# Row pairs read one row lower: two band products per channel in the first spatial convolution of a two-layer metaformer

## The edit

The staged plane of a channel gets two more slots, one before the 28 row pairs and one behind them, both zero. ACT writes the pairs into slots 1 to 28. POOL then moves the upper row of each pair (partitions 0 to 55) one slot down, by a multiplication with one. Slot s then holds rows 2s-1 and 2s, and the output pair k (rows 2k and 2k+1) needs slots k and k+1 alone: two band products, each over all 224 columns. Of the first band matrix 224 columns are loaded for 336. POOL's body now begins with the move, and TensorE waits for the move where it waited for ACT's copy. The 5x5 convolutions keep three products; the bands of phase G use the same memory under another name.

```diff
-    b_w0 = place("b_w0", [POS, DEEP, KC], F32)
-    b_w1 = place("b_w1", [POS, DEEP, KC], F32)
+    W1C = KC
+    b_ws = place("b_ws", [POS, DEEP * (2 * POS + W1C)], F32)
+    b_w0 = b_ws[:, 0:DEEP * 2 * POS].rearrange("p (b c) -> p b c", b=DEEP)
+    b_w1 = b_ws[:, DEEP * 2 * POS:].rearrange("p (b c) -> p b c", b=DEEP)
+    g_w = b_ws[:, 0:DEEP * KC].rearrange("p (b c) -> p b c", b=DEEP)
...
+    SLOTS = ROW_PAIRS + 2
+    b_su = place("b_su", [POS, 2, T, SLOTS], F32)
...
+            def load_s2(dst, i, k, done):
+
+                for r in range(2):
+                    at = W * (1 - r) + POS * r
+                    sp.dma_start(dst[W * r:W * (r + 1), 0:2 * POS], band_s[i][k, :, at:at + 2 * POS]).then_inc(done, 16)
...
-                        load_s(b_w0[:, j, :], 0, k + 4, b_w0_in[j])
+                        load_s2(b_w0[:, j, :], 0, k + 4, b_w0_in[j])
...
+                def band_up(bank, w, up):
+
+                    o = ps[0:POS, bank, 0:NS].rearrange("p (t k) -> p t k", t=T)
+                    nc.tensor.matmul(o, w[:, 0:POS], up[:, :, 1:ROW_PAIRS + 1], start=True, stop=False)
+                    return nc.tensor.matmul(o, w[:, POS:2 * POS], up[:, :, 0:ROW_PAIRS], start=False, stop=True)
...
-                        pe.wait_ge(b_sx_in, START + n + 4)
+                        pe.wait_ge(b_sx_up, START + n + 4)
                         pe.wait_ge(b_g1s, START + n + 3)
-                        band(1, b_w0[:, b], lambda lo, hi: b_sx[:, w, :, lo:hi]).then_inc(b_s1, 1)
+                        band_up(1, b_w0[:, b], b_su[:, w]).then_inc(b_s1, 1)
...
-                        nc.scalar.activation(b_sx[:, u], spat[:, :, :, at].rearrange("p t k o -> p t (k o)"), ACT.Copy).then_inc(b_sx_in, 1)
+                        nc.scalar.activation(b_su[:, u, :, 1:ROW_PAIRS + 1], spat[:, :, :, at].rearrange("p t k o -> p t (k o)"), ACT.Copy).then_inc(b_sx_in, 1)
...
+                for up in (b_su,):
+                    for slot in (0, SLOTS - 1):
+                        nc.gpsimd.memset(up[:, :, :, slot:slot + 1], 0.0).then_inc(b_edge, 1)
+                wait_all(pool, (b_cols, v + 1), (b_edge, 2 * v + 2), (b_gates, 3 * v + 3))
 
                 def phase_b(k, j, live):
                     n = C * v + k
                     u, w = j % 2, (j + 1) % 2
+                    if live(4):
+                        pool.wait_ge(b_sx_in, START + n + 5)
+                        nc.gpsimd.tensor_tensor(b_su[0:W, u, :, 0:SLOTS - 1], b_su[0:W, u, :, 1:SLOTS], ones[0:W].unsqueeze(2).to_broadcast([W, T, SLOTS - 1]), ALU.mult).then_inc(b_sx_up, 1)
...
-                channels(pool, C, 3, phase_b)
+                channels(pool, C, 4, phase_b)
```

More of the change, by code:

```diff
@@ L243, in metaformer @@
         b_cols = sem("b_g3_cols_zero")
+        b_edge, b_sx_up = sem("b_edge_slots_zero"), sem("b_sx_shifted")
         c_means, c_g3, c_rows, c_wh_ready = sem("c_means"), sem("c_g3"), sem("c_mean_rows"), sem("c_wh_ready")
@@ L505, in phase_g @@
                             sp.wait_ge(g_mm, START + C * v + k + 1)
-                        sp.dma_start(b_w0[:, j, :], band_s[2][k + 4]).then_inc(g_w_in[j], 16)
+                        sp.dma_start(g_w[:, j, :], band_s[2][k + 4]).then_inc(g_w_in[j], 16)
                 channels(sp, C, 4, phase_g)
@@ L769, in phase_g @@
                             pe.wait_ge(g_mul, START + n - 1)
-                        band(b, b_w0[:, b], lambda lo, hi: g_x[:, b, :, lo:hi]).then_inc(g_mm, 1)
+                        band(b, g_w[:, b], lambda lo, hi: g_x[:, b, :, lo:hi]).then_inc(g_mm, 1)
                 channels(pe, C, 2, phase_g)
@@ L1203, in _ @@
         def _(pool):
-            start(pool, a_ones, c_ones, b_cols, b_p1t, b_p2t, b_acct, g_x_in,
+            start(pool, a_ones, c_ones, b_cols, b_edge, b_sx_up, b_p1t, b_p2t, b_acct, g_x_in,
                   *(sm for s in (nA, nD, *nF) for sm in (s.centred, s.normed)))
@@ L1274, in _ @@
                 nc.gpsimd.memset(g3_cols, 0.0).then_inc(b_cols, 1)
-                wait_all(pool, (b_cols, v + 1), (b_gates, 3 * v + 3))
+                for up in (b_su,):
+                    for slot in (0, SLOTS - 1):
+                        nc.gpsimd.memset(up[:, :, :, slot:slot + 1], 0.0).then_inc(b_edge, 1)
+                wait_all(pool, (b_cols, v + 1), (b_edge, 2 * v + 2), (b_gates, 3 * v + 3))
                 def phase_b(k, j, live):
```

## The computation

```python
# x: (32, 56, 56, 96) f32, T = 8 frames per video, so 4 videos
def _L0_conv_ref(x, ...):
    ...
    for l, k in enumerate([k_t0, k_t1]):          # 3 and 5 taps along time
        ctx_t = gelu(dwconv1d(ctx_t, k))
        ctx_all_t = ctx_all_t + ctx_t * gates_t[..., l:l + 1]
    ...
    for l, k in enumerate([k_sp0, k_sp1]):        # 3x3 and 5x5, depthwise, 'SAME'
        ctx = gelu(dwconv2d(ctx, k))
        ctx_all = ctx_all + ctx * gates[..., l:l + 1]
    ...
# then x + conv, an FFN; layer 1: x + gated 5x5 depthwise convolution, an FFN
```

## Where the time went without the edit

| | |
|---|---|
| time, median of 3 runs | 4160.95 us (4159.97 to 4163.74) |
| the profiled execution, its own time | 4160.61 us |
| span of the profile | 4159.0 us |
| TensorE (PE) busy | 3885.2 us, 93% |
| VectorE (DVE) busy | 3137.6 us, 75% |
| ScalarE (ACT) busy | 3098.9 us, 75% |
| GpSimd (POOL) busy | 2196.9 us, 53% |
| mean granted TensorE clock | 0.942 |

### Its profile

The page is one execution under the profiler, slowest core; times in us unless marked ns, Lnnn a source line. Parts: engine busy times, 40 slices in busy tenths (PEclk is TensorE's granted clock), DMA queues, the critical chain, the costliest instruction groups (busy, mean ns, idle before and its releaser), DMA issues. The chain is left out here.

```text
span 4159.0 us, 104845 instructions
## 1 busy us (share of the span) xinstructions
PE 3885.2 (93%) x28408; PEld 3389.7 (82%) x28408; DVE 3137.6 (75%) x8872; ACT 3098.9 (75%) x6238; POOL 2196.9 (53%) x2354
## 2 busy tenths in 40 slices
PE   5999999988999999989899999998899999998977
PEld 4779988877778998879678998887777899787955
DVE  2446658978995666997996665897899566699788
ACT  2457759965997776994898775996599777699477
POOL 1125545666654553666664554566655455366665
PEclk9999999988999999989999999998999999998955
DMA  6945538324445552215344554332444555331512
GB/s 187 264 126 140 140 104 215 80 76 108 120 115 135 139 139 76 78 51 130 100 121 124 139 140 105 80 78 74 109 118 117 134 139 139 77 77 51 133 44 57
DMA packets 591959, 475.98 MB, mean 114 GB/s; under 512 B 357450, under 2 KB 570059, under 8 KB 591563
## 3 DMA queue, kind: packets, MB, share of 16 engines
q1 hardware_dynamic: 591658, 472.16, 43.2%
HBM read 392.16 MB, written 125.27 MB: 124 GB/s over the span
## 5 line engine op out<-in xcount | busy, mean ns | idle before, releaser
L718 PE MATMUL ps<-b_sx,b_w 112*112 112x216 f32 (+1 forms) x4608 | 932.0, 352 | 40.0 <-DMA b_w<-band_s 30.2
L718 PEld LDWEIGHTS ps<-b_sx,b_w 112*112 112x112 f32 x4608 | 820.3, 179 | 79.7 <-issue 41.6
L322 POOL TENSOR_TENSOR f_x<-f_xn,st_rstd 112x768 fp8e5<-112x768 f32 x224 | 345.9, 1544 | 646.4 <-DVE st_rstd L314 326.3
L803 ACT ACTIVATE f_h<-ps 128x1344 f16<-128x1344 f32 x448 | 575.2, 1284 | 41.3 <-PE ps L544 35.6
L318 POOL TENSOR_TENSOR f_xn<-spat,stats 112x768 f32<-112x768 f32 x224 | 515.8, 2303 | 167.1 <-DVE stats L300 164.2
L1283 POOL TENSOR_TENSOR p2t<-g2t,second 128x196 f32<-128x196 f32 x384 | 230.5, 600 | 579.7 <-ACT g2t L942 579.1
L718 PE MATMUL ps<-g1s,b_w 112*112 112x216 f32 (+1 forms) x2304 | 488.9, 348 | 0.0
L1155 DVE TENSOR_REDUCE second<-ps 112x224 f32 (+1 forms) x384 | 150.4, 392 | 432.7 <-ACT ps L944 432.7
L808 ACT ACTIVATE f_h<-f_h 128x1344 fp8e5<-128x1344 f16 x336 | 444.6, 1323 | 0.0
L718 PEld LDWEIGHTS ps<-g1s,b_w 112*112 112x112 f32 x2304 | 401.8, 176 | 15.4
L544 PE MATMUL ps<-f_xT,w1q 96*128 96x448 fp8e5 x1344 | 372.6, 390 | 41.5 <-ACT f_h L803 40.8
(11 more groups left out here) (110 smaller groups left out, 9317.7 us busy)
## 6 DMA issues: line engine op xcount, KB each, us to landing
b_w<-band_s SPq DMA_DIRECT2D x1536, 73.5 KB
b_w<-band_s SPq DMA_DIRECT2D x384, 147.0 KB, 2.2
b_wt<-band_t SPq DMA_DIRECT2D x384, 144.0 KB, 2.2
a_x<-in_x_dram SPq DMA_DIRECT2D x112, 336.0 KB, 3.4
q_scratch<-second SPq DMA_DIRECT2D x112, 336.0 KB, 3.6
second<-q_scratch SPq DMA_DIRECT2D x112, 336.0 KB, 3.2
c_x<-in_x_dram SPq DMA_DIRECT2D x224, 168.0 KB, 2.4
out_dram<-spat SPq DMA_DIRECT2D x112, 336.0 KB, 3.2
```

What stands on the lines that cost most here:

```text
L322: nc.gpsimd.tensor_tensor(dst, src, wide(st_rstd[:, s.slot + n % 2, :]), ALU.mult, **cast).then_inc(s.normed, 1)
L718: mm = nc.tensor.matmul(o[:, :, lo:hi], w[:, POS * (1 - off):POS * (2 - off)], rhs(lo + off, hi + off), start=(i == 0), stop=(i == 2))
L803: nc.scalar.activation(f_h16[:, h], ps[:, 0:HB, 0:HALF], ACT.Copy).then_inc(sF[l].h16, 1)
```

## Expected

The prediction took TensorE to bound the channel loop with both depthwise convolutions. From 4161 us it took off 133 us of TensorE time and added 4 us of start-up, giving 4032 us, range 4018 to 4070.

## On the chip

New time over old: 0.9679, so faster.

The changed kernel takes 4025.03 us (median of 4 runs, 4020.29 to 4035.74) against 4160.46 us for the kernel before on the same chip (4 runs): ratio 0.9679, 95% interval 0.9658 to 0.9700. Timed again beside the experiments, it gave 0.9679 (0.9651 to 0.9707). The profiled execution took 4027.5 us, with a span of 4024.7 us and a mean granted clock of 0.940.

What follows compares the result with a forecast made beforehand.

Steps and rivals of the forecast that it cites:

- The limit: In the channel loop of both depthwise convolutions TensorE sets the pace, busy for 100 of 100 us at clock 1.00.
- The size of the gain: First spatial convolution: four instructions instead of six take 0.75 us for 1.09, saving 0.35 us per channel, 133 us in all.
- The move on POOL is hidden: Channel loop: the added POOL instruction takes 0.75 us, making POOL 2.55 us of a 2.87 us channel, 0.3 to spare.
- The staging order: Channel loop: the move follows ACT's copy (ends 405.43), done at 406.2; first product reads after about 409.7, leaving slack.
- The narrow loads: First convolution's band loads: narrower ones relieve a DMA at 0.53 that nobody waits for.
- The added start-up: Each video's start: first channel's move and zeroing the edge slots cost perhaps 1 us per video, 4 us in all.
- The contrary case: Channel loop: a POOL move of about 1.6 us sets 3.4 us per channel, about 4230 us; chance of slower 0.05.

## Afterwards

### Why the prediction was right

The prediction was 4032 us with a range of 4018 to 4070; measured were 4025.03 us, 0.2% less.

- **The limit.** It said that TensorE sets the pace of the channel loop with both convolutions, since it was busy for 100 of 100 us at a granted clock of 1.00. This is the main cause of the outcome, and the runs show it from both sides: with two instructions fewer per channel TensorE's busy time fell by 133.1 us and the span by 134.3 us, and with one product put back, everything else of the change kept, the kernel took 4160.54 us, 0.38% more than the kernel before (4144.11 us on that chip).
- **The size of the gain.** It took 0.35 us per channel from the 1.09 us that six instructions needed, so 133 us over 384 channels (worked out exactly, 1.09 - 0.75 is 0.34 and 384 x 0.35 is 134; both slips are within 3 us). A channel went from 3.22 to 2.87 us. The step held to within the resolution of the trace.
- **The move on POOL is hidden.** It was priced at 0.75 us from a POOL operation of 224 elements at 768 ns, which left 0.3 us of slack. It took 567 ns, and POOL was busy for 78% of the round, 2.25 of 2.87 us. This term was mis-sized on the safe side, by 0.18 us, and cost nothing since it lay off the path: with the move left out altogether the kernel had ratio 0.9701 (0.9674 to 0.9728) to the kernel before, not less than the 0.9679 with it. The nearest row in size was not the nearest in kind: at 3.4 ns per column that operation reads one operand column by column out of a plane, the move reads runs of 29 and took 2.4 ns per column. That the layout is the reason was not tested.
- **The staging order.** It said that a plane which ACT has copied by 405.43 us is first read after about 409.7, so that a move in between would not be felt, and that POOL's other products could come later. The conclusion held: TensorE had no idle time from 400 to 500 us of the changed kernel. The reading did not. ACT's copy at 404.82 is the 41st of the kernel before, and the product that starts at 403.83 is the 40th, so the plane is read at 407.05, by the very next product. In the changed kernel the move ends only 0.62 to 0.90 us before the product that reads it (52 channels). The move fitted with much less room than the prediction counted on; the 0.75 us that it was priced at would have fitted as well.
- **The narrow loads.** It said that nobody waits for them. With the narrow loads alone the kernel before kept its time, 4166.94 against 4167.65 us, while the DMA share of phase B fell from 0.53 to 0.46.
- **The added start-up.** It counted 4 us for zeroing the edge slots and for the first move of each video. In the first video the first GELU of the loop starts at 279.18 us in the changed kernel and at 279.17 before, because ACT loads its function table (1.28 us) at that time in both. TensorE's idle time over the whole execution did not grow either, 272.6 us for 273.8. So this term was too large; the 4 us lie within the spread of the timings (4020.29 to 4035.74), which do not show it by themselves.
- **The contrary case.** It said that a move of 1.6 us would make POOL the limit at 3.4 us per channel and the kernel slower than before, at about 4230 us. With three POOL instructions of that shape in place of one, 3 x 0.57 = 1.7 us, a channel took 3.65 us and the kernel 4311.36 us against 4144.11 us before, 4.1% more. The condition was the right one: POOL waited for no other engine and TensorE was busy for 85% of the stretch. Its 3.4 us per channel were for a smaller move than the one tested: the longer move held POOL for 1.97 us and not 1.6 (two waits between its parts, and a first part of 0.72 us for 0.57), while POOL's three products took 1.68 us and not the 1.80 counted, which makes the 0.25 us between 3.4 and 3.65.

### What to carry to other kernels

Where one engine is busy for all of a loop at its full clock, price a change by the instructions that it takes off that engine, and only then ask whether what it puts on the others still fits under the new, shorter round; it is the shorter round that counts, not the old one. Work can be bought off TensorE with a data rearrangement on an engine with slack, here 217.7 us of POOL for 133.1 us of TensorE. Two things have to fit: the engine's whole work under the round, and the rearrangement into the time between the copy that stages the data and the product that reads them. Count which copy belongs to which product before relying on the second; here that time was far shorter than the pipeline's description suggested. From POOL's mean wait of 0.63 us per round (330 to 500 us) and the smallest margin of 0.62 us ahead of the product, an estimate is that the move of 0.57 us could have grown to about 1.2 us before TensorE felt it. Only two sizes were measured: at one move POOL's work, 78% of the round, cost nothing, and at three times the move the loss was larger than the gain of the whole change.

### What the runs showed of the hardware that was not expected

- A DVE product of two operands of 224 columns that both lie in SBUF, the on-chip memory (`p1s`), takes 382 ns (median in the kernel before and in the changed kernel), but 1910 ns where POOL works without a gap. All its executions in the kernel with the move made three times as long, from the view of its line:

```profile
L1181 DVE TENSOR_TENSOR p1s<-g1s,b_sx x384: 381/1910/1937, 282.1 to 3689.6; 112x224 f32<-112x224 f32 x192
```

  In the timeline it starts at 401.83 us, 0.04 us after a POOL product, and ends at 403.76, when that product and the two behind it are done (403.51); the POOL instruction that follows takes 0.72 us for 0.57. The DVE instructions of the same loop with one operand in PSUM, TensorE's output memory, kept their durations (0.56 and 0.53 us). The Trainium skill says that where a DVE instruction has two SBUF inputs while a GpSimd one reads SBUF, the second to issue "fully blocks until the first finishes" ("SBUF — State Buffer", Summary: rules for kernel authors). The trace agrees that DVE is blocked, but the wait lasted through three POOL instructions and not one.
- In the changed kernel, where POOL has idle time in each round, `p1s` was held up far less: from 330 to 500 us it took 410 ns on average against 382 before, 769 ns at most over the execution, and DVE had 0.73 us per channel idle to absorb it. It is not the move that does this: with the move left out `p1s` took 498 ns on average in the same stretch. With the third product put back and the move kept it took 382. So how long it takes changes with where POOL's work falls in the round, which no run varied by itself.
- A POOL product over 56 partitions and 232 columns took 567 ns, less than one over 128 partitions and 196 columns (595 ns) in the same loop.
